# Gate and up weights of 16 experts: kept on chip and read by register, instead of fetched for every slot tile

**Trace summary.** How to read it: one execution, slowest core, us unless ns; L and a number is a source line. 1 busy time by engine, 2 the same in 40 slices (tenths; PEclk the granted TensorE clock), 3 DMA queues, 4 the chain that set the end, 5 groups by cost and what they waited for, 6 DMA issues and landing times.

```text
span 565.1 us, 10667 instructions
## 1 busy us (share of the span) xinstructions
PE 475.7 (84%) x3494; PEld 374.4 (66%) x3494; DVE 381.0 (67%) x777; ACT 253.5 (45%) x538; POOL 256.2 (45%) x227
## 2 busy tenths in 40 slices
PE   0688999999878689999999967999688888888993
PEld 0456766666645578888888647778566666666872
DVE  4667777677587357977778846764377777777367
ACT  0456665565633155443444413312266676665210
POOL 3365464645560461133321204337376666666460
PEclk9799999999999899999999976699799999999997
DMA  5930000004940000000000000025889999995373
GB/s 174 342 127 2 2 0 0 1 2 164 406 175 0 0 1 2 2 0 0 0 0 0 1 0 2 0 89 222 289 307 376 361 363 355 363 354 196 108 219 139
DMA packets 32078, 72.64 MB, mean 129 GB/s; under 512 B 4913, under 2 KB 5425, under 8 KB 31665
## 3 DMA queue, kind: packets, MB, share of 16 engines
q1 hardware_dynamic: 23984, 55.64, 26.9%
q0 software_dynamic: 2560, 8.39, 4.5%
q10 hardware_dynamic: 5504, 8.23, 3.9%
HBM read 49.44 MB, written 22.81 MB: 128 GB/s over the span
## 4 chain that ended last, share of the span: by engine, by line
PE 42%; issue 19%; DVE 16%; POOL 10%; ACT 8%; DMA 3%; SPq 1%; DVEq 0%; ACTq 0%; POOLq 0%
PE banks L1219 6%; PE banks L1394 5%; PE banks L1221 5%; PE banks L1220 5%; POOL PT L442 4%; DVE Wh L1160 3%; ACT SXh L718 3%; PE banks L1429 3%; POOL Pb L440 3%; POOL xs L509 3%; PE banks L1415 2%; PE banks L1564 2%; DVE Vs L1181 2%; DMA X<-in_x 2%; DVE Vs L1177 2%
## 5 line engine op out<-in xcount | busy, mean ns | idle before, releaser
L440 POOL TENSOR_TENSOR Pb<-Pb,rsums 128x512 f32<-128x512 f32 x32 | 34.9, 1090 | 57.4 <-DVE rsums L846 57.4
L1219 PE MATMUL banks<-Wh,SXh 128*128 128x256 f32 (+1 forms) x156 | 51.7, 332 | 6.7 <-DVE SXl L1099 6.1
L516 POOL TENSOR_TENSOR Wl<-Pb,Wh 128x1024 fp32r<-128x1024 f32 x17 | 40.6, 2390 | 25.0 <-ACT Wh L714 25.0
L479 POOL TENSOR_TENSOR XNTh<-KTh,block_mask 128x512 fp32r<-128x512 f32 x16 | 16.7, 1045 | 76.7 <-DVE KTl L953 76.7
L841 DVE TENSOR_REDUCE neg_max<-banks 128x1 f32<-128x512 f32 x64 | 41.0, 684 | 13.9 <-PE banks L1257 13.9
L1220 PE MATMUL banks<-Wl,SXh 128*128 128x256 f32 (+1 forms) x156 | 48.7, 312 | 0.0
L1221 PE MATMUL banks<-Wh,SXl 128*128 128x256 f32 (+1 forms) x156 | 48.5, 311 | 0.0
L516 POOL TENSOR_TENSOR Wl<-PT,Wh 128x1024 fp32r<-128x1024 f32 x16 | 38.6, 2412 | 20.8 <-ACT Wh L714 20.8
L648 ACT ACTIVATE PT<-banks 128x512 f32<-128x512 f32 x32 | 19.1, 598 | 55.2 <-PE banks L1415 55.2
L564 ACT ACTIVATE Pb<-banks,neg_max 128x512 f32<-128x512 f32 x32 | 22.0, 689 | 41.2 <-DVE neg_max L841 41.2
L1219 PEld LDWEIGHTS banks<-Wh,SXh 128*128 128x128 f32 x156 | 30.5, 196 | 11.2 <-DVE SXl L1099 7.0
(11 more groups left out here) (217 smaller groups left out, 1364.5 us busy)
## 6 DMA issues: line engine op xcount, KB each, us to landing
Pb<-in_w_all SPq DMA_DIRECT2D x17, 512.0 KB, 5.5
xs<-zeros SPq DMA_DIRECT2D x8, 1024.0 KB, 13.9
PT<-in_w_all SPq DMA_DIRECT2D x16, 512.0 KB, 5.5
ys<-CTX ACTq DMA_DIRECT2D x31, 256.0 KB, 5.2
Pb<-in_w_all SPq DMA_DIRECT2D x17, 256.0 KB, 4.2
Pb<-xs SPq DMA_DIRECT2D x16, 256.0 KB, 5.5
PT<-in_w_all SPq DMA_DIRECT2D x16, 256.0 KB, 4.4
PT<-xs SPq DMA_DIRECT2D x15, 256.0 KB, 5.6
```

The lines of the kernel that those rows point to most:

```text
L440: gp.tensor_tensor(p_rows(n, 0), p_rows(n, 0), rsums[:, 2 * n:2 * n + 1].broadcast_to([P, D]), op=ALU.mult).then_inc(a_norm, 1)
L516: gp.tensor_tensor(Wl[:, v, 0:W_GU], raw_gu(s % RAW), Wh[:, v, 0:W_GU].bitcast(F32), op=ALU.subtract).then_inc(r_wlg, 1)
L1219: pe.matmul(out, lhs_h, rhs_h, start=first, stop=False)
```

**Old kernel.**

| | before |
|---|---|
| median of 3 runs | 566.26 us (565.19 to 566.5) |
| the profiled execution, its own time | 566.99 us |
| its span in the trace | 565.1 us |
| PE, DVE busy | 475.7 us (84%), 381.0 us (67%) |
| POOL, ACT busy | 256.2 us (45%), 253.5 us (45%) |
| DMA moved | 72.64 MB |

**Reference program.**

```python
x = x + _L0_xattn_ref(_layernorm(x), ctx, ...)
x = x + _L0_ffn_ref(_layernorm(x), ...)
x = x + _L1_xattn_ref(_layernorm(x), ctx, ctx, ...)
x = x + _L1_ffn_ref(_layernorm(x), ...)

def _moe_forward(x2, gate_w, w_gate_up, w_down, shared_w_gate_up, shared_w_down):
    g_s, u_s = split(x2 @ shared_w_gate_up.T)
    shared_out = silu(g_s) * u_s @ shared_w_down.T
    probs = softmax(x2 @ gate_w.T)
    topk_vals, topk_idx = top_k(probs, 2)
    combine = sum(one_hot(topk_idx, 16) * (topk_vals / sum(topk_vals)))
    g, u = split(einsum('th,eih->eti', x2, w_gate_up))
    out_e = einsum('eti,ehi->eth', silu(g) * u, w_down)
    return einsum('eth,te->th', out_e, combine) + shared_out
```

**Modification.** All gate and up weights go into one array `GU` (16 x 1024 per partition, the space of six earlier tiles), loaded in parts as the second attention and the gate stage free that space. ACT and POOL read the tile's expert from `tile_expert` into a register and index `GU` with it. SP now streams only rows (into half of `CTX`) and down weights (into the space of four small weight tiles). The two shared-expert tiles behind the loop are loaded into `CTX` when its slot rows are done.

```diff
-        w1q = sb("w1q", [P, HC, HEADS_PER_GROUP, P])
+        GU = sb("GU", [P, EXPERTS, W_GU])
+        Pb = part_of_gu(0, 4).rearrange("p (v a n) -> p v a n", v=2, a=4)
+        PT = part_of_gu(4, 4).rearrange("p (v a n) -> p v a n", v=2, a=4)
+        XN = part_of_gu(8, 2).rearrange("p (u n) -> p u n", u=4)
+        XNT = part_of_gu(10, 2).rearrange("p (u h t) -> p u h t", u=4, h=HC)
+        w1q = part_of_gu(12, 2)...
+        w1o = part_of_gu(14, 2)...
...
-        raw = [big[:, v].rearrange("p a n -> p (a n)") for big in (Pb, PT) for v in range(2)]
+        slot_rows_in = CTX[:, RAW:2 * RAW, :]
+        late_gu = [CTX[:, RAW + 2 * c:RAW + 2 * c + 2, :].rearrange("p a n -> p (a n)") for c in range(2)]
+        raw_down = [lora_in[...], lora_out[:, :], w1k[...], w1v[...]]
...
-        def raw_gu(r):
-            return raw[r][:, D:D + W_GU]
+        def raw_gu(engine, base, s):
+            if s >= SLOT_TILES:
+                return late_gu[s - SLOT_TILES]
+            e = engine.value_load(tile_expert[0:1, ds(counter(base)(s), 1)], min_val=0, max_val=EXPERTS - 1)
+            return GU[:, ds(e, 1), :].rearrange("p o n -> p (o n)")
...
-        LAPS = (SLOT_TILES - HEAD) // RAW
+        LAPS = (SLOT_TILES - HEAD) // RAW - 1
...  (SP)
+            def load_gu(first, last):
+                for e in range(first, last):
+                    sp.dma_start(GU[:, e, :], io["w_all"][e][:, 0:W_GU]).then_inc(ld_gu, 16)
+            sp.wait_ge(c_wl, 1)
+            load_gu(14, 16)
+            sp.wait_ge(c_qps, PAIRS)
+            load_gu(12, 14)
+            sp.wait_ge(c_pt, UNITS * PAIRS)
+            load_gu(0, 4)
+            sp.wait_ge(c_pv, UNITS * PAIRS)
+            load_gu(4, 8)
+            sp.wait_ge(g_l, PAIRS)
+            sp.wait_ge(g_cp, PAIRS)
+            sp.wait_ge(g_lps, PAIRS)
+            load_gu(8, 12)
...  (fetch)
-                if s >= RAW:
-                    sp.wait_ge(r_wlg, n(s - RAW + 1))
-                sp.dma_start(raw_gu(r), w[:, 0:W_GU]).then_inc(ld_gu[r], 16)
+                    sp.wait_ge(r_xt, s - 1)
+                    c = s - SLOT_TILES
+                    sp.dma_start(late_gu[c], w[:, 0:W_GU]).then_inc(ld_late[c], 16)
...  (POOL, split_gu)
-                gp.tensor_tensor(Wl[:, v, 0:W_GU], raw_gu(s % RAW), Wh[:, v, 0:W_GU].bitcast(F32),
+                gp.tensor_tensor(Wl[:, v, 0:W_GU], raw_gu(gp, base, s), Wh[:, v, 0:W_GU].bitcast(F32),
                                  op=ALU.subtract).then_inc(r_wlg, 1)
...  (ACT, gu_high)
-                act.wait_ge(ld_gu[s % RAW], laps(base, s))
+                if s >= SLOT_TILES:
+                    act.wait_ge(ld_late[s - SLOT_TILES], 16)
+                elif s == 0:
+                    act.wait_ge(g_chain, WEIGHED + ROUTE_STEPS)
+                    act.wait_ge(ld_gu, 16 * EXPERTS)
...
-                act.activation(Wh[:, v, 0:W_GU], raw_gu(s % RAW), ACT.Copy).then_inc(r_whg, 1)
+                act.activation(Wh[:, v, 0:W_GU], raw_gu(act, base, s), ACT.Copy).then_inc(r_whg, 1)
```

More of the change, by code:

```diff
@@ L81, in build, with part_of_gu @@
         br = sb("br", [P, LORAS])
-        w1q = sb("w1q", [P, HC, HEADS_PER_GROUP, P])
+        GU = sb("GU", [P, EXPERTS, W_GU])
+        def part_of_gu(first, count_):
+            return GU[:, first:first + count_, :].rearrange("p e n -> p (e n)")
+        Pb = part_of_gu(0, 4).rearrange("p (v a n) -> p v a n", v=2, a=4)
+        PT = part_of_gu(4, 4).rearrange("p (v a n) -> p v a n", v=2, a=4)
+        XN = part_of_gu(8, 2).rearrange("p (u n) -> p u n", u=4)
+        XNT = part_of_gu(10, 2).rearrange("p (u h t) -> p u h t", u=4, h=HC)
+        w1q = part_of_gu(12, 2).rearrange("p (h a n) -> p h a n", h=HC, a=HEADS_PER_GROUP)
+        w1o = part_of_gu(14, 2).rearrange("p (a n) -> p a n", a=HEADS_PER_GROUP)
         w1k = sb("w1k", [P, HC, P])
         w1v = sb("w1v", [P, HC, P])
-        w1o = sb("w1o", [P, HEADS_PER_GROUP, D])
         gate_t = sb("gate_t", [P, HC, EXPERTS])
@@ L91, in build @@
         rstd = sb("rstd", [P, PAIRS])
-        XN = sb("XN", [P, 4, D])
-        XNT = sb("XNT", [P, 4, HC, P])
         XNTh = sb("XNTh", [P, PAIRS, HC, P], F32R)
@@ L101, in build @@
         Vs = sb("Vs", [P, 2, 4, P])
-        Pb = sb("Pb", [P, 2, 4, D])
-        PT = sb("PT", [P, 2, 4, D])
         Osb = sb("Osb", [P, 2, 4, P])
@@ L174, in build @@
         RAW = 4
-        raw = [big[:, v].rearrange("p a n -> p (a n)") for big in (Pb, PT) for v in range(2)]
+        slot_rows_in = CTX[:, RAW:2 * RAW, :]
+        late_gu = [CTX[:, RAW + 2 * c:RAW + 2 * c + 2, :].rearrange("p a n -> p (a n)") for c in range(2)]
+        raw_down = [lora_in[:, :, :].rearrange("p h n -> p (h n)")[:, 0:D], lora_out[:, :],
+                    w1k[:, :, :].rearrange("p h n -> p (h n)"), w1v[:, :, :].rearrange("p h n -> p (h n)")]
         Yst = CTX[:, 0:RAW, :]
@@ L213, in build @@
         ld_w = [sem(f"ld_w{v}") for v in range(2)]
-        ld_slots, ld_gu, ld_dn, st_y = [[sem(f"{n}{v}") for v in range(RAW)] for n in ("ld_slots", "ld_gu", "ld_dn", "st_y")]
+        ld_slots, ld_dn, st_y = [[sem(f"{n}{v}") for v in range(RAW)] for n in ("ld_slots", "ld_dn", "st_y")]
+        ld_gu = sem("ld_gu")
+        ld_late = [sem(f"ld_late{c}") for c in range(2)]
         xs_filled, dispatched = sem("xs_filled"), sem("dispatched")
@@ L252, in build @@
         SLOT_STEP, ROUTE_STEPS = 14, 18
-        def raw_gu(r):
-            return raw[r][:, D:D + W_GU]
+        def raw_gu(engine, base, s):
[3 more added lines that the diff above has]
+            return GU[:, ds(e, 1), :].rearrange("p o n -> p (o n)")
         def raw_dn(r):
-            return raw[r][:, D + W_GU:]
+            return raw_down[r]
         def slot_rows(list_, k):
@@ L363, in fetch @@
                         sp.wait_ge(dispatched, 16 * TOP_K * PAIRS)
-                    sp.dma_start(raw[r][:, 0:D], slot_rows(io["xs"], n(s))).then_inc(ld_slots[r], 16)
+                    sp.dma_start(slot_rows_in[:, r, :], slot_rows(io["xs"], n(s))).then_inc(ld_slots[r], 16)
                 if s >= RAW:
@@ L513, in split_gu @@
             def split_gu(base, s):
-                v = s % 2
-                gp.wait_ge(r_whg, counter(base)(s + 1))
-                gp.tensor_tensor(Wl[:, v, 0:W_GU], raw_gu(s % RAW), Wh[:, v, 0:W_GU].bitcast(F32),
+                n, v = counter(base), s % 2
+                gp.wait_ge(r_whg, n(s + 1))
+                gp.tensor_tensor(Wl[:, v, 0:W_GU], raw_gu(gp, base, s), Wh[:, v, 0:W_GU].bitcast(F32),
                                  op=ALU.subtract).then_inc(r_wlg, 1)
-            with gp.Fori(0, WEIGHTS // RAW) as i:
+            with gp.Fori(0, SLOT_TILES // RAW) as i:
                 for s in range(RAW):
                     split_gu(i, s)
-            for s in range(WEIGHTS // RAW * RAW, WEIGHTS):
+            for s in range(SLOT_TILES // RAW * RAW, WEIGHTS):
                 split_gu(None, s)
+            gp.wait_ge(r_wlg, WEIGHTS)
             for r in range(RAW):
@@ L1552, in turn_slots @@
                 for h in range(HC):
-                    last = pe.transpose(bank(4 + v)[:, h * P:(h + 1) * P], raw[r][:, h * P:(h + 1) * P], ident[:, :])
+                    last = pe.transpose(bank(4 + v)[:, h * P:(h + 1) * P], slot_rows_in[:, r, h * P:(h + 1) * P],
+                                        ident[:, :])
                 last.then_inc(r_xt, 1)
```

**Predicted.** The prediction took the slot loop to be bound by the computing chain of ACT, DVE and PE, not by transfers. From 566.3 us, 4 us for longer slots less 2 us at the loop's start gave 568.3 us, range 562 to 576.

**Outcome.** Change in run time: +4.4%.

The changed kernel took 591.21 us (median of 4 runs, 586.61 to 594.77), the kernel before 566.24 us (565.19 to 566.5): ratio 1.0442, 95% interval 1.0386 to 1.0497. It is 25 us slower. The profiled execution took 591.7 us, its span is 590.0 us.

A forecast was written before the change was run, and what follows sets the result against it.

The forecast's parts named there:

- Fewer streamed bytes win nothing in the loop: Routed-slot loop: nothing waits for the nearly full DMA queues, so halving the streamed bytes removes nothing there.
- A register load delays ACT by about 0.78 us: Slot loop: ACT's 0.90 us idle a slot absorbs its 0.78 us load; POOL's subtract starts another 0.8 us later.
- one of the long kind: Slot loop: slots of 3.8 instead of 3.5 us; half of some 28 slots gain 0.3 us, about 4 us slower.
- The loads fit in if they stay under 1 us each: POOL's 2.40 us of work and 0.78 us load fit 3.5 us; loads over 1 us each stretch slots, towards 576 us.
- The loop starts 1.2 to 2 us earlier: Loop start: without ACT's weight wait the split starts at about 403.4 instead of 404.6 us, up to 2 us won.
- The early loads of 8 MB cost nothing: During attention and gate: the early weight loads run where the DMA queues idle and cost nothing.

The follow-up runs named there:

- POOL's load alone: The changed kernel with POOL's register load kept and ACT's taken away (ACT splits weights of expert s mod 16): 576.91 us, ratio 1.0175.

**Why the prediction was wrong.**

The prediction said 568.3 us; 591.21 us was measured. The main cause of the loss is a collision of two engines in the slot loop: each slot, ACT and POOL load the expert's number into a register right ahead of their instruction, POOL's subtract of 2.4 us is delayed by that, and DVE's cast of the down weights, which is on the chain that sets a slot's length, cannot run until POOL's instruction ends. Between the first and the last slot the casts took 21.7 us more in all (38.6 for 16.9), the loop 27.0 us more. Putting only two unused register loads into the kernel before gave 589.57 us; taking only the two loads out of the changed kernel gave 565.65 us; leaving them in and cutting POOL's instruction to a quarter of its columns gave 563.22 us; moving the two loads ahead of the engines' waits gave 566.46 us. The kernel before took 566.24 us, and 565.48 us beside these runs.

Point by point:

- *Fewer streamed bytes win nothing in the loop.* Right. Without the register loads the changed kernel ran at a ratio of 1.0011 (0.9988 to 1.0034) to the kernel before, with a DMA share in the loop of 0.72 instead of 0.98. The queues were full, but from the second slot on no engine of the kernel before waited for a transfer in the loop.
- *A register load delays ACT by about 0.78 us and POOL by the same again, and ACT's idle time just absorbs it.* Right in the size, not quite in the rest. On POOL the load itself took 0.29 us (median), and POOL's subtract began 0.81 us behind the end of ACT's copy (443.46 to 444.27 us), 0.07 us before. On ACT the load took 0.63 us (median; 0.28 to 1.00), longer than on POOL, and the copy behind it began 0.73 and 1.34 us behind the start of ACT's evacuation (451.37 to 452.10 us, 445.05 to 446.39 us), for 0.18 us before. After a long slot the idle time did not absorb that: from 451.4 to 453.1 us ACT's load and its copy stand on the chain of waits.
- *POOL's subtract then lies over the cast in every slot, and that makes each slot one of the long kind, 0.3 us for every second slot, about 4 us.* This is the step that failed. The overlap was the right mechanism, its price was wrong: about 4 us forecast, 27.0 us measured in the loop, 21.7 us of it casts. The prediction took a cast of 0.71 us as the price of any overlap, against 0.42 us without one. But that cast had met only the last 0.44 us of POOL's instruction (433.64 to 434.08 us) and waited for its end; and the cast of 0.42 us at 430.15 us had met POOL as well, its last 0.10 us. A held cast lasts for what is left of POOL's instruction plus 0.29 us, and so grows with the delay: 1.22 to 2.17 us in the slots that were the long ones already, medians of 0.82 and 0.87 us in the others. So the slots that the prediction left as they were, because their cast lay under POOL already, lost most: 5.13 us for 3.74 each, 20.8 us in the loop. The half that it expected to gain 0.3 us each gained 0.4 us each, 6.2 us in all. The row held the rule, had the end of POOL's instruction been set beside the end of the cast; the duration alone hid it.
- *The loads fit in if they stay under 1 us each.* Wrong in what it looked at: it asked whether POOL's work and its load still fit into a slot of 3.5 us. They do, and in the loop no wait of PE for POOL is on record; what counted was what ran beside POOL.
- *The loop starts 1.2 to 2 us earlier, since ACT no longer waits for the second slot's weights.* Not seen in the changed kernel. From the start of POOL's last scatter issue to the end of the first slot's activation product it took 15.1 us after (392.06 to 407.17) and 15.0 us before (394.87 to 409.86). ACT's wait is gone, but POOL now runs the subtracts of both first weight tiles back to back right behind the scatter, and a DVE subtract with two operands in SBUF stands through both of them. These are DVE and POOL of the changed kernel:

```profile
392.38 5.88 DVE L1136 TENSOR_TENSOR SXl<-Osb,SXh 128x512 fp32r<-128x512 f32 x1 [0.70 <-ACT SXh L738]
398.18 0.41 DVE L1197 CAST Wh<-lora_in 128x512 fp32r<-128x512 f32 x1
```

```profile
393.05 4.65 POOL L548 TENSOR_TENSOR Wl<-GU,Wh 128x1024 fp32r<-128x1024 f32 x2
```

  The DVE subtract takes 0.69 us elsewhere; here it held up the down projection of the shared expert, which PE has to finish before the loop. It looks to have hung on a hair: POOL's subtract began 0.67 us behind the start of DVE's. With POOL's load alone it was 0.68 us, and DVE's subtract took 5.90 us and the stretch 16.5 us; in the four other variants of the changed kernel it was 0.69 to 0.71 us, DVE's subtract took its 0.69 us, and the stretch took 14.2 to 14.3 us. So about 0.8 us of the forecast 1.2 to 2 us is there when that collision is missed. The 2.7 us by which the loop of the profiled execution did begin earlier come from the gate stage ahead of it: there the 32 gate matmuls took 4.00 and 4.09 us in the changed kernel and 6.85 and 3.75 us in the kernel before, with a granted clock of 0.70 and 0.60 (341 to 358 us). Whether the change has a part in that stays open: of the six profiled executions with the changed kernel's gate stage four had 0.70 to 0.74 there and two 0.60 (with neither register load and with POOL's load alone); the two with the gate stage of the kernel before had 0.60.
- *The early loads of 8 MB cost nothing.* Borne out by the run without register loads, which has them.

The Trainium skill, in "SBUF — State Buffer", section "SBUF: two separate sides", says that a DVE instruction in a two-port mode, or with two SBUF inputs against a GpSimd instruction that reads SBUF, and a GpSimd instruction take the shared ports as an exclusive lock: whichever starts first has them for the whole instruction, and the other fully blocks. The traces agree with the blocking: 1.98 us for the cast at 444.96 us, ended 0.29 us behind POOL, 2.72 us for DVE's subtract with both operands in SBUF at 536.68 us, and 0.69 us, unchanged, for DVE's subtract with one operand in PSUM. In which mode the cast runs no trace here shows. By the recorded starts the order does not hold everywhere: at 392.38 us DVE's subtract began 0.67 us ahead of POOL's and was still the one that waited. With the rule of blocking the collision would have been priced by POOL's remaining time.

What stays open: of the 27.0 us of the loop the casts are 21.7, and one DVE subtract of 2.72 us instead of 0.69 us (536.68 us), held by POOL in the same way, is 2.0. The other 3.3 us were not taken apart. In that loop the granted PE clock was 0.90 (404 to 520 us) against 0.97 before, and in some slots ACT's late copy stood on the chain ahead of its next evacuation; how much either took was not measured alone.

**What to carry to other kernels.**

When an instruction slides along in time, look at what then runs beside it, and measure a known collision from the end of the one engine's instruction to the end of the other's, not by how long the slowed one took. A pair that touches already is the one that loses most, since all of the delay goes into it. Load registers ahead of an engine's wait, in its idle time, not between the wait and the instruction that others wait for: here that place alone was worth 25 us. And full DMA queues (a share of 0.98) were no limit here, since no engine waited for them.

**What the runs showed of the hardware.**

- DVE's f32 cast from SBUF to SBUF stands still while POOL runs a two-operand subtract on SBUF, and ends 0.27 to 0.29 us behind it (27 casts of 0.61 to 2.17 us in the changed kernel's loop; alone 0.42 us). DVE's subtract with an operand in PSUM does not (0.69 us either way).
- DVE's subtract with both operands in SBUF (0.69 us alone) is held too, and ended 0.54 us behind POOL's subtract (2.72 us, begun 0.16 us after it).
- A DVE instruction that waits in this way did not come in between two POOL instructions that follow each other at once: it took 5.88 us across 4.65 us of two POOL subtracts, though the first of them began 0.67 us after it. Where POOL's subtract began 0.69 to 0.74 us after it, in six of the eight profiled executions, it took 0.69 us, in all six beside POOL's last scatter issue. So the scatter issue did not hold it, and the recorded start of a DVE instruction did not secure it against POOL.
- A register load of one number from SBUF took 0.29 us (median) on POOL and 0.63 us (0.28 to 1.00) on ACT.
